# Graph attention in two layers: the factors of a node spread into the bank of the logits and copied behind the weighting of V, and a product set ahead of the scan of maxima

### What is the reference?

```python
q, k, v = (h @ W + b).reshape(n, 8, 16)            # for each of Wq, Wk, Wv
k_j, v_j = k[src], v[src]                           # second layer: + (edge_attr @ We)
logits = sum(q[dst] * k_j, axis=-1) / sqrt(16)      # per edge and head
m = segment_max(logits, dst)
p = exp(logits - m[dst])
alpha = p / segment_sum(p, dst)[dst]
agg = segment_sum(alpha[..., None] * v_j, dst)      # per node
x = ...                                             # projection, residual, norm, ffn
```

### Which lines change?

`gain_at_d`, the spread of a node's factors, moves from PSUM bank 7, where the turned weights `alpha_t` are, to bank 6, where the turned logits `logits_t` are. Its copy by VectorE, `scale_at_d`, moves from ahead of the four `weigh` to behind them. TensorE's `turn_logits` of a batch now waits until the copy for the batch before it is done. And VectorE's first product of a batch moves from between the two scans of maxima of the batch before to ahead of both.

```diff
-        sum_col, gain_at_d = PS[7][:, 420:421], PS[7][:, 424:424 + J]
+        sum_col, gain_at_d = PS[7][:, 420:421], PS[6][:, P:P + J]
         logits_t, alpha_t = PS[6][:, 0:P], PS[7][:, 0:P]
...
                 def turn_logits(n):
                     pe.wait_ge(*done("l_ready", n * 4 + (4 * G * l + 4)))
+                    pe.wait_ge(*done("rcs_ready", n + G * l))
                     te.transpose(logits_t, Ls[:, :], ident[:, :]).then_inc(S["lt_ready"], 1)
...
                 def round(n, c, i=0, logits=True, soft=True, sums=True, more=True):
                     if logits:
                         add_edges(n, c, i, 0)
+                        products(n, c, 0)
                     if soft:
                         forward_max(n - 1, c - 1)
-                    if logits:
-                        products(n, c, 0)
-                    if soft:
                         backward_max(n - 1, c - 1)
...
                     if soft:
-                        scale_at_d(n - 1, c - 1)
                         for q in range(4):
                             weigh(n - 1, c - 1, q)
+                        scale_at_d(n - 1, c - 1)
```

### Where does the old version spend its time?

One profiled execution on the slowest core, in us unless ns is written; L12 is line 12 of the kernel. 1 busy time (PEld: TensorE's weight loads), 2 busy tenths in 40 slices (PEclk: granted clock), 3 DMA queues, 4 the chain that ended last, 5 costly groups with the idle time before them and its releaser, 6 DMA issues.

```text
span 1666.7 us, 34670 instructions
## 1 busy us (share of the span) xinstructions
PE 1236.8 (74%) x8060; PEld 1056.8 (63%) x8061; DVE 1226.3 (74%) x2699; ACT 849.8 (51%) x2586; POOL 970.2 (58%) x1011
## 2 busy tenths in 40 slices
PE   2646677777777777689977787887887787886790
PEld 1235667666766666559546787776777787775590
DVE  4185788878787887745446888888888888886547
ACT  1222466666666666435432645655655645644351
POOL 0058777777777777220137667667667667670352
PEclk9976778878787888759987987888887887887695
DMA  9423444444444443200035444444444444430001
GB/s 168 83 75 89 123 126 124 125 126 124 124 124 118 121 124 119 61 1 0 32 105 152 125 126 134 121 124 133 123 127 130 124 124 134 120 105 1 1 0 39
DMA packets 83377, 168.02 MB, mean 101 GB/s; under 512 B 25960, under 2 KB 45515, under 8 KB 83237
## 3 DMA queue, kind: packets, MB, share of 16 engines
q0 software_dynamic: 39936, 109.11, 23.4%
q1 hardware_dynamic: 38447, 55.92, 12.1%
q10 hardware_dynamic: 4880, 1.88, 0.7%
HBM read 158.29 MB, written 8.54 MB: 100 GB/s over the span
## 4 chain that ended last, share of the span: by engine, by line
PE 41%; POOL 24%; issue 15%; DVE 12%; SPq 2%; DMA 2%; ACT 1%; DVEq 1%; POOLq 0%; ACTq 0%
POOL KV L413 24%; PE PS L653 8%; PE PS L654 7%; PE PS L706 5%; PE PS L664 5%; PE PS L798 3%; PE PS L632 3%; PE PS L789 3%; DVE OH L1000 2%; DVE KV L910 2%; DVE PR L917 2%; DMA KV<-kv_table,idx 1%; DVE Ls L924 1%; PE PS L771 1%; PE PS L631 1%
## 5 line engine op out<-in xcount | busy, mean ns | idle before, releaser
L413 POOL DMA_INDIRECT KV<-kv_table,idx x832 | 893.7, 1074 | 424.6 <-issue 346.8
L653 PE MATMUL PS<-QT,OHT 128*128 x1664 | 403.9, 331 | 45.8 <-issue 22.8
L654 PE MATMUL PS<-QT,OHT 128*128 x1664 | 380.4, 317 | 0.0
L653 PEld LDWEIGHTS PS<-QT,OHT 128*128 128x128 f32 x1664 | 315.0, 236 | 55.8 <-issue 52.6
L549 ACT ACTIVATE AGG<-AGG,PC,RCS x832 | 320.9, 386 | 4.2 <-ACT AGG L545 4.2
L654 PEld LDWEIGHTS PS<-QT,OHT 128*128 128x128 f32 x1664 | 312.0, 233 | 0.0
L706 PE MATMUL PS<-OH,KV 128*128 128x128 f32 x1664 | 235.1, 287 | 8.1 <-ACT AGG L549 5.3
L541 ACT ACTIVATE PC<-PS 128x4 f32<-128x4 f32 x208 | 36.1, 173 | 392.9 <-PE PS L706 382.5
L706 PEld LDWEIGHTS PS<-OH,KV 128*128 128x128 f32 x1664 | 212.6, 200 | 12.0 <-issue 9.8
L545 ACT ACTIVATE AGG<-PS 128x127 f32 x832 | 218.1, 262 | 2.9
L917 DVE TENSOR_TENSOR PR<-KV,PS 128x512 f32<-128x512 f32 x208 | 140.6, 676 | 34.1 <-DMA KV<-kv_table,idx 20.9
(11 more groups left out here) (159 smaller groups left out, 1597.9 us busy)
## 6 DMA issues: line engine op xcount, KB each, us to landing
REL<-rel_dram SPq DMA_DIRECT2D x52, 512.0 KB
KV<-kv_table,idx POOLq DMA_INDIRECT x832
EA<-in_edge_batch SPq DMA_DIRECT2D x52, 256.0 KB, 3.9
kv_table<-KV SPq DMA_DIRECT2D x52, 128.0 KB, 1.7
AGG<-in_dst SPq DMA_DIRECT2D x8, 211.2 KB, 13.2
Y<-in_src SPq DMA_DIRECT2D x8, 208.0 KB, 13.3
out<-Y SPq DMA_DIRECT2D x2, 448.0 KB
idx<-in_src_batch SPq DMA_DIRECT2D x52, 8.0 KB, 1.7
```

The lines of the kernel that those rows point to most:

```text
L413: g.indirect_dma_start(KV[:, s, j, :], None, kv_table, bass.IndirectOffsetOnAxis(ap=idx[:, s, j:j + 1], axis=0)).then_inc(gathered[s][hh], 16)
L653: te.matmul(o, OHT[:, q // 2, 0, e0:e0 + P], QT[:, ds(blk, P)], start=True, stop=False)
L654: last = te.matmul(o, OHT[:, q // 2, 1, e0:e0 + P], QT[:, ds(blk + P, P)], start=False, stop=True)
```

### What were the times without the change?

| what | value |
|---|---|
| measured, three runs | median 1660.39 us (1659.09 to 1663.15) |
| profiled execution | 1668.79 us, span 1666.7 us |
| busy share of the span | PE 74%, DVE 74%, POOL 58%, ACT 51% |
| chain that ended last | PE 41%, POOL 24%, issue 15%, DVE 12% |
| busy in 400 to 500 us (first layer) | POOL 76.97, DVE 81.55, PE 75.14 us |
| busy in 1200 to 1300 us (second layer) | POOL 68.51, DVE 86.64, PE 81.09 us |
| wait of `scale_at_d` for the spread, 1000 to 1400 us | 20.2 us in 16 rounds |

### What was predicted before the run?

The prediction took the TensorE-VectorE chain to bound the second layer and GpSimd's gathers, without reserve, the first. 1660.4 + 14 + 9 gave some 1683 us, put at 1681 as gathers may swallow some; 8 times in 10 between 1668 and 1695.

### Faster or slower?

Run time went up by 1.3%.

| | median | lowest to highest | runs |
|---|---|---|---|
| before | 1659.84 us | 1657.15 to 1663.91 | 10 |
| changed | 1681.48 us | 1674.91 to 1688.23 | 9 |

The ratio is 1.0128, 95% interval [1.0103, 1.0153]. The profiled execution of the changed kernel took 1690.7 us, its span is 1688.7 us (before: 1668.79 and 1666.7), so both profiled executions are some 9 us above their medians and can be compared.

A forecast was written before the change was run, and what follows sets the result against it.

The forecast's parts named there:

- a sum of 14 + 9: Both layers: 14 us for the second and 9 us for the first, added to 1660.4 us, some 1683 us.
- The second layer's term: Second layer, row and column of maxima: 0.55 us later in each of 25 rounds, 14 us.
- the first layer's: First layer, the sum that frees the gather buffer: 0.7 us later, half counted, 0.35 us in 25 rounds, 9 us.
- The main cause, the second layer: Second layer: product ahead of the forward scan makes the row and column of maxima come about 0.55 us later.
- No gain from an earlier weighting: Second layer: weighting V earlier gains nothing, as the first edge addition starts only when TensorE delivers it.
- the opposite, a kernel of 1646 us: Second layer: if the wait for the spread paces it, weighting 0.3 us sooner in 50 rounds; faster by over 0.3%: chance 0.10.
- TensorE at the turn of the logits, first layer: First layer: the turn waits for the copy behind the weighting and starts about 1 us later; the second sum 0.7 us.
- no reserve: First layer: GpSimd's gathers set the pace, each going just as TensorE's sum releases its buffer; 0.35 us a round, 9 us.
- the reading of one gather, at 417.74 us: First layer: this gather goes 0.30 us after the last, just as TensorE's sum releases its buffer, taken as no reserve.

### Why was the prediction right in its time, and wrong in the first layer?

A "round" below is the time from one batch of edges to the next within a layer, the mean of 20.

**The time.** 1681 us was forecast with a range of 1668 to 1695, and the median is 1681.48. That the number fits so closely is luck in part: the two layers add 19.5 us in the profiles, against a sum of 14 + 9 that was then lowered to 21. The second layer's term was 1 us short, and the first layer's was twice what the layer measured.

**The main cause, the second layer: right.** The product set ahead of the forward scan of maxima holds that scan up by 0.76 us: it starts 2.03 instead of 1.27 us behind the edge addition, VectorE's first work of a round there. The scan's last column goes to TensorE, which answers with the row and later the column of maxima. Before, TensorE came to the row of maxima 0.25 us after the scan was through and did not wait for it; now it stands idle for 0.49 us, the column of maxima comes later, and VectorE, which already waited 0.48 us for it, waits 0.73. Forecast was 0.55 us a round and 14 us in the layer; measured are 0.55 us (25.06 to 25.60) and 15.0 us. With the product's move alone the kernel took 1672.6 us, ratio 1.0068 [1.0047, 1.009], and the second layer's round the same 25.60 us; with all of the change but this move the round was 25.03 us. Another explanation, that VectorE merely loses the instruction between two that depend on each other, fell for the scans: with the product behind both of them they stand back to back, and the kernel took 1659.97 us, ratio 0.9986 [0.9957, 1.0016]. The 0.21 us between the addition and the product that reads it are part of the scan's delay.

**No gain from an earlier weighting: right.** The prediction said that weighting V sooner gains nothing in the second layer, and gave a small chance to the opposite, a kernel of 1646 us. VectorE begins the next edge addition only when TensorE delivers it. With the copy of the factors moved behind the weighting, and the product left where it was, VectorE's wait ahead of the weighting shrank from 20.2 to 16.2 us in 16 rounds of the second layer, its wait ahead of the edge addition grew from 9.3 to 13.9 us, and the round stayed, 25.03 against 25.06 us.

**TensorE at the turn of the logits, first layer: the wait was right, the way to the time was wrong.** In the changed kernel TensorE turns the logits of a batch only when VectorE has copied the factors of the batch before. It does wait there, as forecast (0.74 us idle in one round of the changed kernel; forecast was a start 1 us later). Spread and copy moved alone make the first layer's round 21.45 us instead of 21.28; in the changed kernel without the wait, with the spread in a bank of its own, it is 21.15 instead of 21.50 us. The prediction then said that GpSimd's gathers ran with no reserve against TensorE's sums, which free the buffers, so that 0.7 us of delay would cost half, 0.35 us a round and 9 us. Measured are 0.22 us a round and 4.6 us in the layer, and in neither kernel does a gather wait for a sum beyond the gap of 0.3 us that lies between any two. The step that failed is the reading of one gather, at 417.74 us, for which the profile names TensorE's sum as releaser. Its idle time of 0.30 us was the ordinary gap, and it is the 14th gather of its batch. That sum, which ended at 417.62 us, freed the buffer of the next batch, whose first gather began at 421.51 us, 3.9 us later. From the kernel before:

```profile
416.46 1.16 PE L706 MATMUL PS<-OH,KV 128*128 128x128 f32 x8
...
417.74 0.95 POOL L413 DMA_INDIRECT KV<-kv_table,idx  x1 [0.30 <-PE PS L706]
...
421.51 1.02 POOL L413 DMA_INDIRECT KV<-kv_table,idx  x1 [0.30 <-issue]
```

For the first gather into a freed buffer this distance was 2.7 to 4.4 us in 18 batches in a row of the first layer. Where gathers were made quicker in the changed kernel, so that GpSimd does wait for sums, it was 0.81 us. So the kernel before had a reserve of at least 1.9 us there, where the prediction had none.

**What stands in its place.** There are two paces in the first layer: that of the gathers, and that of the exchange, the chain in which TensorE and VectorE wait for each other. The exchange alone needs 20.5 us a round or less before and 21.5 us in the changed kernel. The gathers need more than their bare time: VectorE writes one-hot rows for the sums twice a round (`windows`, 128 x 1024 elements from two inputs in SBUF), and a gather that starts while it does is held until 0.82 us after their end. Before, the gathers were the slower side at 21.28 us, VectorE waited for their rows (8.4 us in 20 rounds, in the changed kernel not once), and four fifths of the exchange's extra microsecond went unseen under them. The main cause of the first layer's loss is therefore that the exchange, with the turn's wait in it, has become the slower side. Two runs show the paces. With one input of `windows` in PSUM no gather over 1.4 us is left in the changed kernel, but its round stays at 21.58 us while GpSimd waits 27.3 us in 20 rounds. The same edit in the kernel before makes the round 20.49 us.

The Trainium skill, "SBUF — State Buffer", section "SBUF: two separate sides", says that VectorE and GpSimd share one pair of ports as an exclusive lock, which a VectorE instruction with two SBUF inputs takes against a GpSimd operation that reads SBUF, and that whoever starts first keeps it for its whole instruction; by that rule a gather, which takes its indices from SBUF, is blocked until the end of such a one-hot instruction if it starts inside it. The trace of the changed kernel agrees on the gathers that started 0.1 us or more behind the instruction's start: 37 of 37 ended 0.81 to 0.83 us behind its end. It does not agree on those that started 0.01 to 0.03 us behind it: 19 such gathers of the kernel before took 0.95 us each, as if free, and there the measurement decides.

**The longer gathers of the changed kernel are a companion of the loss and not its cause.** They grew from 1024.6 to 1038.2 ns on average, which alone would make up the 0.22 us. But removing the holds gave nothing back, and VectorE did not wait for a gather. When the exchange is the slower side, the gathers run ahead until they meet `windows`, and the holds then fill what would be waiting. That last sentence is my reading of the runs; no run moved the phase by itself.

**What stays open.** The product's move and the rest were timed alone at ratios of 1.0068 and 1.002, together 1.009, and the change as a whole at 1.0128. The two intervals together reach from 1.0047 to 1.013, that of the whole from 1.0103 to 1.0153, so whether the parts cost more together than apart is not settled. In the profiles the two alone add 11.7 and 6.3 us in the layers, 18.0 together, against 19.5. How the extra microsecond of the exchange in the first layer divides was not taken apart either. The rounds suggest that its parts overlap: with the product alone the first layer's round was 21.22 us and with the rest alone 21.45 us, and in both VectorE waited for gathered rows only 0.2 us in 20 rounds, so each may well lengthen the exchange by most of what both do.

### What carries over to other kernels?

In this kernel a VectorE instruction that TensorE answers belonged ahead of one that nobody waits for: a product of 0.69 us set ahead of a scan cost 0.55 us a round, while behind both scans it cost nothing. Before a slack is called used up, look whether the idle time that the profile names is more than the engine's ordinary gap, and which instruction really needs what was released. And when a pace maker hides a quicker loop beneath it, a change that slows this loop shows only the part that comes out on top; speeding up the pace maker shows the rest.

### What did the runs show of the hardware?

GpSimd's gather of 128 rows takes 0.95 us, but one that starts while VectorE runs an instruction with two SBUF inputs of 128 x 1024 elements ends 0.81 to 0.83 us after that instruction, up to 1.87 us in all. A gather that started with the instruction was not held: in the kernel before it began at 405.78 and the gather at 405.79, and the gather took 0.95 us. With one of the two inputs in PSUM the instruction takes 1212 ns, no more than before, and holds no gather. I had not looked for this, and it is worth more than the whole change: in the kernel before that one edit gives 1640.31 us, ratio 0.9866 [0.9832, 0.9901].

Two SBUF inputs are not needed for a hold. VectorE's other one-hot rows (a comparison of 128 x 1024 bf16 elements with a column, one tensor input, 0.75 us or a little more) held gathers too: in the kernel before 32 gathers began inside one between 200 and 640 us and all ended 0.81 to 0.82 us behind it. In the kernel before with the edit these holds are still there, one gather of up to 1.41 us in nearly every round, and no run removed them.

The Trainium skill, "PSUM — Partial Sum Buffer", section "Terms", says that a write by TensorE and an access by VectorE to one bank and quadrant at the same time is an error. That is what the turn's wait in the changed kernel guards against, since the turn writes the bank that the copy reads; no run here shows what such a collision does.
